# Rows for the scatter patch: stored and loaded back in one transfer, or gathered again in eight

## The chip, the cores and the metric

One core of one Trainium2 chip runs the whole program. The core has five engines with their own instruction streams: TensorE (PE), VectorE (DVE), ScalarE (ACT), GpSimd (POOL) and SyncE (SP), which here issues most of the DMAs. Sixteen DMA engines move data between HBM and the on-chip memory (SBUF). The metric is device time in microseconds, the median of several runs of the same program.

## The reference

The input `x` is 16 images of 128 channels by 16384 pixels in float32. One layer adds two residual branches.

```python
x = x + conv(ln_c(x), w)          # conv: gram = xf xf^T / N per image, y = gram xf, out = w y
t = tokens(x)                     # [16, 16384, 128]
logits = ln_t(t) @ gate_w.T + gate_b           # 64 experts
probs = softmax(logits, axis=tokens)
vals, idx = top_k(probs, 8)                    # 8 tokens for each expert and image
gathered = ln_t(t)[idx]                        # 64 * 8 rows an image
pooled = sum_k gathered * vals                 # one vector for each expert and image
h = gelu([pooled, 1] @ weight1)                # 64 experts, 128 -> 512
out = [h, 1] @ weight2                         # 512 -> 128
t = t.at[idx].add(out * vals)                  # scatter-add to the chosen tokens
x = image(t)
```

So out of 16384 tokens an image only the chosen ones (at most 512 rows, some chosen by several experts) are changed by the second branch. All other tokens pass from the first branch to the output, transposed.

## The kernel before, in words

An image is called a batch `b`, 0 to 15. It is cut in two halves and in 16 chunks (512 pixels of each half), so there are 256 chunks. For each half the kernel looks for the 8 best tokens of each expert, and thus holds 128 rows of partitions (64 experts x 2 halves) with `K = 8` slots each. `RU_all[:, b, k]` holds 128 row numbers for slot k; `R_all` and `W_all` hold the same numbers as floats and the weights, where a weight of zero marks a slot that was not among the best 8 of both halves.

**First stage** (a software pipeline over steps `t`, one chunk a step). SP loads a chunk of `x` (`load_x`, 512 KB, 21 buffers), PE transposes it, ACT copies it to token form (`Y`), DVE, POOL and ACT work out the norms, PE makes the Gram matrix and the convolution, DVE adds the residual, and SP stores the new tokens to `tok_scratch` in HBM (`store_tok`, 512 KB a chunk). Behind that run the logits, their best 8 per chunk, and for each finished batch the choice of the rows over several steps. Then POOL fetches the chosen rows of the batch from `tok_scratch` into the tile `G` (128 partitions x 8 slots x 128 channels, 512 KB) with eight indirect DMAs (`gather`, L410, one a step), DVE takes their statistics (L750, in step `taken_at(b)`), POOL works out their scale and multiplies `G` by it in place (`weights`, `weigh`, L423, from the next step on), and PE sums them into `pooled` (`pool_rows`, L924). The next batch's gathers into `G` wait for that. For the last batch the steps follow each other with nothing between, because all 256 chunks are done by then.

**Expert stage.** SP streams the weights of 64 experts in 16 groups of 2 MB through 7 buffers, five of which were filled before; PE, ACT and DVE work through `up`, `turn`, `gelu`, `down` a group at a time, and SP stores each group's outputs (L314) and loads them all back at the end (`O2`). On DVE the first three batches' patch matrices are made at the same time (`patch_rows`). POOL meanwhile runs the 24 `gather_patch` DMAs of batches 0 to 2 (L450), once the last batch's `pool_rows` is done.

**Output stage.** For each batch the kernel adds `patch` to the chosen rows in HBM before it loads the tokens for the output:

- `gather_patch(b, k)` (POOL, L450) fetches the same rows as `gather` did a second time, without scale, into the tile `G2[b % 3]`, which is one of three pieces of SBUF (`G` itself, a piece of `Y`, a piece of `zT`).
- `patch_rows(b, part)` (DVE) compares the row numbers of the batch with each other, so that a row chosen several times gets the sum of all its weights in every copy; it needs the row numbers broadcast over partitions, which SP loads with `load_rb(b)` (L300). `patch(b)` (PE, L1012) multiplies by the expert outputs, and `patch_add(b)` (DVE, L808) adds the result to `G2[b % 3]`, behind a wait on `g_loaded`.
- `scatter_patch(b, k)` (POOL, L458) writes the 128 rows of slot k back to `tok_scratch`. Each waits until the slot before has landed. POOL runs them in the order of `w`: four times the pair of `scatter_patch(w, k)` and `scatter_patch(w - 1, 4 + k)`, and after each pair two gathers of batch `w + 1`.
- SP waits for all 8 scatters of a batch and then loads its tokens in four blocks of 2 MB (L326, 5 buffers), and after them `load_rb(b + 3)`. PE transposes the blocks (L1029), ACT (L597) and DVE (L859) copy them to two output buffers, ACT issues the 2 MB stores.

DMAs issued by SP stand in one queue, those of ACT in a second and POOL's in a third.

Of the kernel before, what the change touches and what calls it, by code (L numbers as in the profile page):

```python
# [5 lines left out]
B, C, N = 16, 128, 128 * 128  # L6
E, H, O, K = 64, 512, 128, 8
# [3 lines left out]
NCH = B * NG  # L11
RX = 21
RY = 21
# [23 lines left out]
def build(nc, x, conv_w, gate_w, gate_b, w1, w2, out):  # L37
    f32, u32 = mybir.dt.float32, mybir.dt.uint32
# [2 lines left out]
    tok = [nc.dram_tensor(f"tok_scratch{b}", (2, T, N // (2 * T), C), f32, kind="Internal").ap() for b in range(B)]  # L41
    tok_rows = [t.rearrange("h p t c -> (h p t) c") for t in tok]
    rowd = nc.dram_tensor("row_scratch", (B, 128, K), f32, kind="Internal").ap()
    eout = nc.dram_tensor("eout_scratch", (E, 32, O), f32, kind="Internal").ap()

    ctx = ExitStack()
    with ctx:
# [3 lines left out]
        def sem(name):  # L51
            return ctx.enter_context(nc.semaphore(name))
# [9 lines left out]
        G = sb("G", [128, K, 128])  # L62
# [47 lines left out]
        RU_all = sb("RU_all", [128, B, K], u32)  # L110
# [24 lines left out]
        G2 = [G, Yf[:, YE + 10624:YE + 11648].rearrange("p (k c) -> p k c", k=K), zT[:, 0, :, :]]  # L135
# [3 lines left out]
        tok_stored = [sem(f"tok_stored{s}") for s in range(RY)]  # L139
# [27 lines left out]
        em_ready = sem("em_ready")  # L167
        rows_ready = sem("rows_ready")
        rows_stored = sem("rows_stored")
        gathered = sem("gathered")  # L170
        last_gathered = [sem(f"last_gathered{q}") for q in range(K // 2)]
        u_step = sem("u_step")
# [2 lines left out]
        pool_rows_done = sem("pool_rows_done")  # L175
# [12 lines left out]
        g_loaded = [sem(f"g_loaded{s}") for s in range(3)]  # L188
        scattered = [sem(f"scattered{s}") for s in range(3)]
# [31 lines left out]
        def taken_at(b):  # L221

            return LATE_TAKEN.get(b, b * NG + TAKEN)
# [22 lines left out]
        @block.sync  # L246
        def _(sp):
            sp.dma_start(gram[:, :], conv_w).then_inc(s_small, 16)
            sp.dma_start(BT[0:E, :], gate_w).then_inc(s_small, 16)
            for h in range(2):  # L250
                sp.dma_start(gb[h * E:(h + 1) * E, :], gate_b.rearrange("(e a) -> e a", a=1)).then_inc(s_small, 16)

            def load_x(u):
                i, k = u // NG, u % NG
                src = x[i].rearrange("c (h n) -> c h n", h=2)
                sp.dma_start(X[:, u % RX, :, :], src[:, :, k * 512:(k + 1) * 512]).then_inc(x_loaded[u % RX], 16)

            def store_tok(a):
                i, k = a // NG, a % NG
                sp.dma_start(tok[i][:, :, 4 * k:4 * k + 4, :].rearrange("h p t c -> p h t c"),  # L260
                             Y[:, a % RY, :, :].rearrange("p (h t) c -> p h t c", h=2)).then_inc(tok_stored[a % RY], 16)

            def load_w(g):
                s = g % NS
                sp.dma_start(W1[s], w1[g * EQ:(g + 1) * EQ, 0:C, :].rearrange("e c h -> c e h")).then_inc(w_loaded[s], 16)
                sp.dma_start(W2[s].rearrange("p e a o -> p e (a o)"),
                             w2[g * EQ:(g + 1) * EQ, 0:H, :].rearrange("e (p a) o -> p e (a o)", a=HC)).then_inc(w_loaded[s], 16)

            for u in range(RX):
                load_x(u)  # L270
            for t in range(0, LAST + 1):
                if has_after(t):
                    sp.wait_ge(conv_done, 2 * t + 2)
                    if t + RX < NCH:
                        load_x(t + RX)
                    if t in (238, 242, 246, 250, 255):
                        load_w((238, 242, 246, 250, 255).index(t))
                    sp.wait_ge(x2T_ready, 2 * t + 2)
                    store_tok(t)
                b = at(t, PICK + 8)  # L280
                if b is not None and b < B - 1:
                    sp.wait_ge(rows_ready, b + 1)
                    sp.dma_start(rowd[b], R_all[:, b, :]).then_inc(rows_stored, 16)

            for s in range(RY):
                sp.wait_ge(tok_stored[s], 16 * ((NCH - 1 - s) // RY + 1))
            sp.wait_ge(z2_ready, 2 * NCH)
            sp.dma_start(W1b, w1[:, C, :]).then_inc(b_loaded, 16)
            for h in range(2):
                sp.dma_start(W2b[h * E:(h + 1) * E, :], w2[:, H, :]).then_inc(b_loaded, 16)  # L290
            for g in range(NW, NS):
                load_w(g)
            sp.wait_ge(rows_ready, B + 3)
            sp.dma_start(rowd[B - 1], R_all[:, B - 1, :]).then_inc(rows_stored, 16)

            def load_rb(b):
                if b >= 2:
                    sp.wait_ge(a_ready, b - 1)
                for h in range(2):
                    sp.dma_start(Rb[b % 2][h * E:(h + 1) * E, :],  # L300
                                 rowd[b, h * E:(h + 1) * E, :].rearrange("i g -> (i g)").unsqueeze(0).to_broadcast([E, E * K])
                                 ).then_inc(rb_loaded[b % 2], 16)

            sp.wait_ge(rows_stored, 16 * B)
            load_rb(0)
            load_rb(1)
            for g in range(NQ):
                if g + NS < NQ:
                    sp.wait_ge(down_done, g + 1)
                    load_w(g + NS)  # L310
                if g == 6:
                    load_rb(2)
                sp.wait_ge(o_ready, g + 1)
                sp.dma_start(eout[g * EQ:(g + 1) * EQ].rearrange("e b o -> (e b) o"), Osb[g % 2]).then_inc(o_stored[g % 2], 16)  # L314
            for s in range(2):
                sp.wait_ge(o_stored[s], 16 * (NQ // 2))
            for h in range(2):
                sp.dma_start(O2[h * E:(h + 1) * E], eout[:, 0:B, :]).then_inc(o2_loaded, 16)

            for b in range(B):  # L320
                sp.wait_ge(scattered[b % 3], 128 * (b // 3 + 1))
                for j in range(NJ):
                    n = b * NJ + j
                    if n >= NW:
                        sp.wait_ge(tr_done, 8 * (n - NW) + 8)
                    sp.dma_start(xin[n % NW], tok[b][:, :, j * (JT // T):(j + 1) * (JT // T), :].rearrange("h p t c -> p h t c")  # L326
                                 ).then_inc(blk_loaded[n % NW], 16)
                if b + 3 < B:
                    load_rb(b + 3)

        @block.gpsimd
        def _(pool):
# [86 lines left out]

            def weigh(b, part):  # L420

                for k in range(2 * part, 2 * part + 2):
                    ins = pool.tensor_scalar(G[:, k, :], G[:, k, :], rw[:, k:k + 1], 1.0, ALU.mult, ALU.mult)  # L423
                if part == 3:
                    ins.then_inc(u_ready, 1)
# [18 lines left out]
                        if t == fetched_at(b, k):  # L444
                            gather(b, k)

            def gather_patch(b, k):
                if b >= 3:
                    pool.wait_ge(scattered[b % 3], 128 * (b // 3))
                pool.indirect_dma_start(out=G2[b % 3][:, k, :], out_offset=None, in_=tok_rows[b][:, :],  # L450
                                        in_offset=bass.IndirectOffsetOnAxis(ap=RU_all[:, b, k:k + 1], axis=0)
                                        ).then_inc(g_loaded[b % 3], 16)

            def scatter_patch(b, k):
                if k == 0:
                    pool.wait_ge(g_added, b + 1)
# [2 lines left out]
                                        out_offset=bass.IndirectOffsetOnAxis(ap=RU_all[:, b, k:k + 1], axis=0),  # L459
                                        in_=G2[b % 3][:, k, :], in_offset=None).then_inc(scattered[b % 3], 16)  # L460

            pool.wait_ge(pool_rows_done, B)
            for s in range(RY):
                pool.wait_ge(tok_stored[s], 16 * ((NCH - 1 - s) // RY + 1))
            for b in range(3):
                for k in range(K):
                    gather_patch(b, k)
            for w in range(B + 1):
                for k in range(K // 2):
                    if w < B:  # L470
                        scatter_patch(w, k)
                    if w >= 1:
                        scatter_patch(w - 1, K // 2 + k)
                    if 3 <= w + 1 < B:
                        gather_patch(w + 1, 2 * k)
                        gather_patch(w + 1, 2 * k + 1)

        @block.scalar
        def _(act):
# [128 lines left out]
        def _(dve):  # L608
# [112 lines left out]
            for t in range(FIRST + 1, LAST + 1):  # L721
# [33 lines left out]
                for n, part in enumerate(parts):  # L755
                    b = at(t, PICK + n)
# [45 lines left out]
            def patch_add(b):  # L802

                dve.wait_ge(patch_done, b + 1)
                dve.wait_ge(g_loaded[b % 3], 128 * (b // 3 + 1))
                for q in range(2):
                    part = G2[b % 3][:, 4 * q:4 * q + 4, :]
                    ins = dve.tensor_tensor(part, bank[6 + q][:, :].rearrange("p (k c) -> p k c", k=4), part, ALU.add)  # L808
                ins.then_inc(g_added, 1)
# [245 lines left out]
```

## Time and profile before

| | |
|---|---|
| median of 3 runs | 2925.41 us (2921.63 to 2929.51) |
| profiled execution | 2922.07 us, span from first to last instruction 2920.3 us |
| busy | PE 2208.6 us (76%), DVE 2227.4 (76%), POOL 1796.1 (62%), ACT 1588.0 (54%) |
| moved by DMA | 606.00 MB, mean 208 GB/s |
| by queue, share of 16 engines | SP 43.0%, ACT 11.3%, POOL 2.6% |
| chain that ended last | POOL 24%, PE 22%, DMA 20%, ACT 19%, issue 10% |

The shares are means over stages that are limited by different things, so the busy times say little by themselves: they have to be read stage by stage. In the views below, L458 and so on are lines of the kernel; SPq, ACTq and POOLq are the queues in which an engine issues DMAs; a duration next to a DMA-issuing instruction is the time that it took to issue, not to move the data; and "landing" is the time from issue until the data is there and its semaphore is set.

### The profile page before, as it was taken

To read this page: it belongs to the slowest core of one execution; us is meant where nothing else is said; L and a number is where in the kernel's file an instruction comes from. 1 tells how busy PE (TensorE), PEld (TensorE's weight loads), DVE (VectorE), ACT (ScalarE), POOL (GpSimd) and SP (SyncE) were. 2 spreads that over 40 slices of the span, in tenths; PEclk is the share of its full clock that TensorE was granted. 3 is DMA by queue.
4 is the path that set the end of the run, shared out by engine and by line. 5 is a ranking of instruction groups with operands and counts; after the bars stand their busy time and mean duration, and the time that the engine had idled before them with its cause. 6 is when DMAs were issued, how large, how long until landed. Compare 5 with 4: busy or idle time off the path is not lost.

```text
span 2920.3 us, 57475 instructions
## 1 busy us (share of the span) xinstructions
PE 2208.6 (76%) x16934; PEld 1859.2 (64%) x16934; DVE 2227.4 (76%) x8402; ACT 1588.0 (54%) x4456; POOL 1796.1 (62%) x5628
## 2 busy tenths in 40 slices
PE   7989899989899898998989989866443445544445
PEld 6777777777777777777777777754233344544445
DVE  6889999999999999999999999976443445534432
ACT  6777777777777777777777777732211121211212
POOL 5666777777777777777777777787603443324410
PEclk9999999999999999999999999997776776767767
DMA  4444444444444444444444444343559999999999
GB/s 153 147 142 136 148 133 152 139 144 143 141 143 142 143 143 145 141 140 144 143 141 147 138 144 142 133 149 120 195 200 372 390 396 384 407 393 383 407 388 413
DMA packets 211529, 606.00 MB, mean 208 GB/s; under 512 B 20240, under 2 KB 22608, under 8 KB 178320
## 3 DMA queue, kind: packets, MB, share of 16 engines
q1 hardware_dynamic: 181520, 442.90, 43.0%
q10 hardware_dynamic: 17408, 134.22, 11.3%
q0 software_dynamic: 12288, 25.19, 2.6%
q8 instruction: 137, 2.24, 0.3%
q14 instruction: 176, 1.44, 0.2%
HBM read 324.31 MB, written 277.94 MB: 206 GB/s over the span
## 4 chain that ended last, share of the span: by engine, by line
POOL 24%; PE 22%; DMA 20%; ACT 19%; issue 10%; DVE 3%; SPq 2%; POOLq 0%; ACTq 0%; DVEq 0%
POOL z L398 12%; PE bank L916 9%; DMA Y<-row_scratch 8%; ACT bank L520 6%; PE bank L886 5%; DMA out_dram<-Y 5%; ACT zT L511 5%; ACT Y L489 5%; PE bank L878 2%; DMA tok_scratch<-G,RU_all 2%; POOL wk L387 2%; POOL pr L391 2%; ACT p L503 2%; POOL wk L386 2%; DMA tok_scratch<-zT,RU_all 2%
## 5 line engine op out<-in xcount | busy, mean ns | idle before, releaser
L398 POOL TENSOR_SCALAR z<-Y,pr 128x128 f32<-128x128 f32 x2048 | 733.3, 375 | 26.6 <-POOL pr L391 0.4
L511 ACT ACTIVATE zT<-Y,pr 128x128 f32<-128x128 f32 x1984 | 653.4, 393 | 13.5 <-POOL pr L391 13.3
L908 PE MATMUL bank<-zT 128*128 128x128 f32 x4096 | 560.8, 282 | 121.7 <-ACT zT L511 121.7
L638 DVE SCALAR_TENSOR_TENSOR Y<-bank,pr,Y 128x128 f32<-128x128 f32 x2048 | 571.0, 341 | 50.8 <-PE bank L878 40.3
L908 PEld LDWEIGHTS bank<-zT 128*128 128x128 f32 x4096 | 494.4, 192 | 168.4 <-ACT zT L511 168.4
L495 ACT ACTIVATE x2c<-bank 128x512 f32<-128x512 f32 x512 | 299.8, 586 | 482.6 <-PE bank L886 482.6
L1029 PE MATMUL bank<-ident,X 128*128 128x128 f32 x2048 | 297.6, 316 | 348.5 <-DVE Y L859 130.2
L1029 PEld LDWEIGHTS bank<-ident,X 128*128 128x128 f32 x2048 | 280.7, 166 | 365.4 <-DVE Y L859 133.4
L878 PE MATMUL bank<-BT,X 128*128 128x128 f32 x4096 | 505.5, 278 | 1.1 <-DVE Y L638 1.1
L878 PEld LDWEIGHTS bank<-BT,X 128*128 128x128 f32 x4096 | 484.4, 195 | 1.7 <-DVE Y L638 1.5
L597 ACT ACTIVATE Y<-bank 128x512 f32<-128x512 f32 x256 | 143.2, 599 | 608.7 <-PE bank L1029 390.9
L645 DVE BATCH_NORM_STATS2 st<-Y 128x6 f32<-128x128 f32 x2048 | 442.6, 279 | 9.3
L630 DVE BATCH_NORM_STATS2 st<-Y 128x6 f32<-128x128 f32 x2048 | 416.2, 276 | 4.2 <-ACT Y L489 4.2
L916 PE MATMUL bank<-x2c,gwT 128*64 128x512 f32 x1024 | 284.6, 628 | 118.7 <-ACT bank L520 117.8
L886 PEld LDWEIGHTS bank<-ident,z 128*128 128x128 f32 x2048 | 234.1, 144 | 214.4 <-POOL z L398 186.6
L859 DVE COPY Y<-bank 128x512 f32<-128x512 f32 x256 | 165.9, 687 | 212.6 <-PE bank L1029 103.0
L886 PE MATMUL bank<-ident,z 128*128 128x128 f32 x2048 | 327.6, 286 | 0.0
L894 PE MATMUL bank<-ident,X 128*128 128x128 f32 x2048 | 306.2, 274 | 2.4 <-ACT Y L489 1.3
L489 ACT ACTIVATE Y<-bank 128x512 f32<-128x512 f32 x512 | 300.2, 586 | 11.8 <-PE bank L894 10.0
L386 POOL TENSOR_TENSOR wk<-p 128x16 f32<-128x16 f32 (+1 forms) x275 | 59.2, 215 | 304.5 <-ACT p L503 304.5
L894 PEld LDWEIGHTS bank<-ident,X 128*128 128x128 f32 x2048 | 240.8, 142 | 3.8 <-ACT Y L489 1.7
L660 DVE MAX8 cand<-bank 128x8 f32<-128x512 f32 x256 | 176.5, 690 | 83.6 <-PE bank L916 83.5
(134 smaller groups left out, 2363.9 us busy)
## 6 DMA issues: line engine op xcount, KB each, us to landing
X<-in_x_dram SPq DMA_DIRECT2D x256, 512.0 KB, 4.1
tok_scratch<-Y SPq DMA_DIRECT2D x256, 512.0 KB, 3.2
X<-tok_scratch SPq DMA_DIRECT2D x64, 2048.0 KB, 17.9
out_dram<-Y ACTq DMA_DIRECT2D x64, 2048.0 KB
X<-in_L_ffn_weight_dram SPq DMA_DIRECT2D x24, 1024.0 KB, 11.6
Y<-in_L_ffn_weight_dram SPq DMA_DIRECT2D x8, 1024.0 KB, 11.5
Y<-row_scratch SPq DMA_DIRECT2D x32, 128.0 KB, 28.7
G<-tok_scratch,RU_all POOLq DMA_INDIRECT x176, 3.7
```

The lines of the kernel that those rows point to most:

```text
L398: ins = pool.tensor_scalar(z2[:, (2 * a + h) % 3, i % 4, :], Y[:, a % RY, i, :], pr[:, a % RP, 8 + i:9 + i], 1.0, ALU.mult, ALU.mult)
L489: act.activation(Y[:, u % RY, 4 * h:4 * h + 4, :].rearrange("p t c -> p (t c)"), XT[h][:, :], ACT.Copy).then_inc(xT_copied, 1)
L511: ins = act.activation(zT[:, w % 2, 4 * h + i, :], Y[:, w % RY, 4 * h + i, :], ACT.Copy, scale=pr[:, t % RP, 4 * h + i:4 * h + i + 1])
L630: ins = dve.bn_stats(st[:, t % 2, i, :], Y[:, u % RY, i, :])
L638: ins = dve.scalar_tensor_tensor(tile, bank[h][:, (i % 4) * 128:(i % 4 + 1) * 128], pr[:, (a - 18) % RP, i:i + 1], tile, ALU.mult, ALU.add)
L645: ins = dve.bn_stats(st[:, a % 2, 8 + i, :], Y[:, a % RY, i, :])
L878: ins = pe.matmul(bank[h][:, i * 128:(i + 1) * 128], X[:, a % RX, h, i * 128:(i + 1) * 128], BT[:, :], start=True, stop=True)
L886: ins = pe.transpose(TC[h][:, i * 128:(i + 1) * 128], z2[:, (2 * a + h) % 3, i, :], ident[:, :])
L894: ins = pe.transpose(XT[h][:, i * 128:(i + 1) * 128], X[:, u % RX, h, i * 128:(i + 1) * 128], ident[:, :])
L908: ins = pe.matmul(GM[:, 0:128], z, z, start=(v % NG == 0 and i == 0), stop=(v % NG == NG - 1 and i == 7))
L916: ins = pe.matmul(LG[h * E:(h + 1) * E, :], gwT[:, :], x2c[:, h, :], start=True, stop=True)
L1029: ins = pe.transpose(bank[m % TB][:, i * 128:(i + 1) * 128], xin[n % NW][:, q // 4, (q % 4) * 4 + i, :], ident[:, :])
```

## The change

The rows that `gather` put into `G` in the first stage are stored to a scratch tensor in HBM before POOL multiplies them in place, with one DMA of 512 KB a batch on SP's queue (`keep_rows`). `weigh` waits for that store. In place of the 8 indirect DMAs of `gather_patch`, SP loads the rows back with one DMA of 512 KB a batch (`load_kept`): those of batches 0 to 2 after the last batch's `pool_rows` and ahead of the expert loop, those of the others behind `load_rb(b + 3)` in the output loop. POOL keeps the scatters alone. SP's first two `load_rb` stand behind the wait for the last store.

```diff
+    kept = nc.dram_tensor("kept_scratch", (B, 128, K * C), f32, kind="Internal").ap()
...
+            def keep_rows(b):
+
+                if b < B - 1:
+                    sp.wait_ge(gathered, 128 * (b + 1))
+                else:
+                    for q in range(K // 2):
+                        sp.wait_ge(last_gathered[q], 32)
+                sp.dma_start(kept[b], G[:, :, :].rearrange("p k c -> p (k c)")).then_inc(rows_kept, 16)
+
             for u in range(RX):
                 load_x(u)
             for t in range(0, LAST + 1):
...
                     sp.dma_start(rowd[b], R_all[:, b, :]).then_inc(rows_stored, 16)
+                for b in range(B):
+                    if t == taken_at(b) and b < B - 1:
+                        keep_rows(b)
...
             sp.dma_start(rowd[B - 1], R_all[:, B - 1, :]).then_inc(rows_stored, 16)
+            keep_rows(B - 1)
...
+            def load_kept(b):
+
+                if b >= 3:
+                    sp.wait_ge(scattered[b % 3], 128 * (b // 3))
+                sp.dma_start(G2[b % 3].rearrange("p k c -> p (k c)"), kept[b]).then_inc(g_loaded[b % 3], 16)
+
             sp.wait_ge(rows_stored, 16 * B)
+            sp.wait_ge(rows_kept, 16 * B)
             load_rb(0)
             load_rb(1)
+            sp.wait_ge(pool_rows_done, B)
+            for b in range(3):
+                load_kept(b)
             for g in range(NQ):
...
                 if b + 3 < B:
                     load_rb(b + 3)
+                    load_kept(b + 3)
...
             def weigh(b, part):
 
+                pool.wait_ge(rows_kept, 16 * (b + 1))
...
-            def gather_patch(b, k):
-                if b >= 3:
-                    pool.wait_ge(scattered[b % 3], 128 * (b // 3))
-                pool.indirect_dma_start(out=G2[b % 3][:, k, :], out_offset=None, in_=tok_rows[b][:, :],
-                                        in_offset=bass.IndirectOffsetOnAxis(ap=RU_all[:, b, k:k + 1], axis=0)
-                                        ).then_inc(g_loaded[b % 3], 16)
-
...
-            pool.wait_ge(pool_rows_done, B)
-            for s in range(RY):
-                pool.wait_ge(tok_stored[s], 16 * ((NCH - 1 - s) // RY + 1))
-            for b in range(3):
-                for k in range(K):
-                    gather_patch(b, k)
             for w in range(B + 1):
                 for k in range(K // 2):
                     if w < B:
                         scatter_patch(w, k)
                     if w >= 1:
                         scatter_patch(w - 1, K // 2 + k)
-                    if 3 <= w + 1 < B:
-                        gather_patch(w + 1, 2 * k)
-                        gather_patch(w + 1, 2 * k + 1)
...
                 dve.wait_ge(patch_done, b + 1)
-                dve.wait_ge(g_loaded[b % 3], 128 * (b // 3 + 1))
+                dve.wait_ge(g_loaded[b % 3], 16 * (b // 3 + 1))
```

## Rows read from the trace of the kernel before

**Rows 1.** The page's slices: GB/s moved by DMA, 40 equal slices.

```profile
GB/s 153 147 142 136 148 133 152 139 144 143 141 143 142 143 143 145 141 140 144 143 141 147 138 144 142 133 149 120 195 200 372 390 396 384 407 393 383 407 388 413
```

**Rows 2.** Busy time by stretch: PE, PEld, DVE, ACT, POOL; PE clock, DMA share, GB/s.

```profile
2197.00:2920.00 723.00, 341.51 (x2464) 320.30 (x2464) 300.37 (x501) 143.22 (x256) 222.07 (x220) 0.71 0.98 397
```

**Rows 3.** DMA queues from 2250 to 2900 us: packets, MB, share of 16 engines.

```profile
q1 hardware_dynamic: 17214, 121.10, 45.8%
q0 software_dynamic: 6528, 13.38, 5.8%
```

**Rows 4.** Chain of waits in order of time: start us, us, what.

```profile
2439.63 1.30 DVE Y L808 x2
...
2469.73 1.39 SPq L326
...
2474.60 30.09 DMA Y<-row_scratch
...
2533.91 1.30 DVE G L808 x2
```

**Rows 5.** By line: landing of SP's token stores (L260); a semaphore wait of SP (L287).

```profile
DMA to landing us min/median/max: 2.7/3.2/8.0
...
L287 SPq EVENT_SEMAPHORE  x1: 28/28/28, 2048.8 to 2048.8; - x1
```

**Rows 6.** POOL in order of time, a middle batch; the page's landing of gathers.

```profile
989.33 1.02 POOL L410 DMA_INDIRECT G<-tok_scratch,RU_all  x1 [0.16 <-issue]
...
1004.72 0.72 POOL L423 TENSOR_SCALAR G<-G,rw 128x128 f32<-128x128 f32 x2
...
G<-tok_scratch,RU_all POOLq DMA_INDIRECT x176, 3.7
```

**Rows 7.** DVE and POOL in order of time, the last batch.

```profile
2072.86 0.49 DVE L750 BATCH_NORM_STATS2 st<-G 128x6 f32<-128x128 f32 x2 [0.93 <-DMA G<-tok_scratch,RU_all]
...
2077.50 3.23 POOL L423 TENSOR_SCALAR G<-G,rw 128x128 f32<-128x128 f32 x8
...
2092.65 1.46 DVE L783 TENSOR_SCALAR Y<-Y,R_all,W_all 128x512 f32<-128x512 f32 x3
```

**Rows 8.** First patch gather, the stretch's busy time, SP's next weight load.

```profile
2085.18 1.01 POOL L450 DMA_INDIRECT G<-tok_scratch,RU_all  x1 [4.45 <-PE bank L925]
...
2084.00:2088.00 4.00, 3.48 (x21) 1.80 (x24) 0.42 (x1) 1.56 (x2) 2.21 (x3) 0.50 0.06 18
...
2093.07 0.37 SPq L265 DMA_DIRECT2D X<-in_L_ffn_weight_dram  x1
```

**Rows 9.** DMA queues from 2096 to 2150 us, POOL's queue.

```profile
q0 software_dynamic: 576, 1.18, 6.1%
```

**Rows 10.** Chain of waits in the expert stage.

```profile
2110.62 12.61 DMA eout_scratch<-Y
```

**Rows 11.** POOL in order of time: scatters of batch 8, then of batch 15.

```profile
2473.74 1.09 POOL L458 DMA_INDIRECT tok_scratch<-zT,RU_all  x1 [6.96 <-DVE zT L808]
...
2479.45 1.00 POOL L458 DMA_INDIRECT tok_scratch<-zT,RU_all  x1 [0.78 <-DMA tok_scratch<-zT,RU_all]
...
2809.55 1.00 POOL L458 DMA_INDIRECT tok_scratch<-G,RU_all  x1 [32.88 <-DVE G L808]
...
2816.04 0.97 POOL L458 DMA_INDIRECT tok_scratch<-G,RU_all  x1 [4.21 <-DMA tok_scratch<-G,RU_all]
```

**Rows 12.** DVE in order of time: patch_add of batches 7, 8 and 14.

```profile
2439.63 1.29 DVE L808 TENSOR_TENSOR Y<-bank,Y 128x512 f32<-128x512 f32 x2 [3.84 <-PE bank L1012]
...
2472.18 1.29 DVE L808 TENSOR_TENSOR zT<-bank,zT 128x512 f32<-128x512 f32 x2 [4.55 <-DMA zT<-tok_scratch,RU_all]
...
2751.44 1.29 DVE L808 TENSOR_TENSOR zT<-bank,zT 128x512 f32<-128x512 f32 x2 [9.95 <-DMA zT<-tok_scratch,RU_all]
```

**Rows 13.** Busy time in two windows of 3 us, columns as in rows 2.

```profile
2440.00:2443.00 3.00, 3.00 (x22) 3.00 (x21) 2.63 (x6) 1.30 (x3) 1.49 (x2) 0.74 1.00 421
...
2455.00:2458.00 3.00, 3.00 (x16) 3.00 (x15) 2.93 (x6) 1.19 (x2) 2.39 (x3) 0.50 0.60 242
```

More of the change, by code:

```diff
@@ L169, in build @@
         rows_stored = sem("rows_stored")
+        rows_kept = sem("rows_kept")
         gathered = sem("gathered")
```

## The prediction

> **What bounds the kernel now.** I read the page's slices first, then the busy time by stretch. The kernel has three stages: up to slice 27 (about 1970 us) the DMA engines move about 143 GB/s; slices 27 to 29 hold the tail of the first stage and the expert stage; from slice 30 on about 390 GB/s flow [rows 1]. In this last stage, the output, the DMA share is 0.98 at 397 GB/s, while PE is busy for 342 of 723 us and POOL for 222 [rows 2]. SP's loads (q1) take 45.8% of the 16 engines over 650 us of it, POOL's gathers and scatters (q0) 5.8% [rows 3]; the rest are output stores.
>
> A full DMA system can still be slowed by the order of its work, so I read the chain of waits next. It repeats every two batches [rows 4]: patch_add of an odd-numbered batch (7, at 2439.63), four rounds of scatters until SP may load the tokens of the batch before (2469.73), a row_scratch load that stands behind 8 MB of token loads in SP's queue (2474.60, 30.09 us), blocks and output stores, and the next odd patch_add (9, at 2533.91). So the period is a sum of DMA latencies: 30 us of scatters, 35 us from SP's release to the landing of the rows at 2504.7, 29 us of blocks and stores. An even batch's patch_add runs in between and is not on this chain.
>
> **Part 1: the store of G in the first stage.** SP stores 512 KB once a batch, 16 times. The nearest row is the token store, of the same size and direction: landing 2.7/3.2/8.0 us (least/median/most) [rows 5]. In a middle batch the last gather is issued at 989.33 and its kind lands after 3.7 us, so by 993.0; the weighing, which now waits for the store, begins at 1004.72 [rows 6]. That leaves 11.7 us for a store of 3.2, at worst 8.0: cost 0, hidden behind POOL's variance, root and scale work. Behind SP's own wait for the gather stand the next X load and token store; X is loaded 21 chunks ahead, so a delay of the gather's 3.7 us costs 0. POOL gets 64 wait instructions; one that was satisfied took 28 ns on SP [rows 5], so 0 to 1.8 us in all, and I take 0, since POOL waits for others at the start of each step.
>
> The last batch is the tight one. Its last gather has landed when DVE reads it at 2072.86, and the weighing starts at 2077.50 [rows 7]: 4.6 us of cover. With some 0.4 us for SP's issue the store lands 3.6 us after the gather: hidden, with 1.0 us to spare. At the worst landing it would cost 8.4 - 4.6 = 3.8 us. I take 0, by the median. load_rb(0) and load_rb(1) move behind this store, to about 2077; DVE first uses their rows at 2092.65 [rows 7], so 0.
>
> **Part 2: the first three patches.** 24 gathers go out of POOL from 2085.18 on, each about 1.25 us after the last [rows 8]. Instead SP issues three loads at about 2085, when the last weighed rows have been multiplied. The DMA engines are nearly idle there, share 0.06 at 18 GB/s in 2084 to 2088, and SP's next weight load is at 2093.07, when down_done lets it go [rows 8]; 1.6 MB at 380 GB/s take 4.1 us and some 3 us of landing, so they are out of the way. What is removed lay in the worst place: from 2096 to 2150, the full stretch of the weight loads, the gathers took 6.1% of 54 us, that is 3.3 us [rows 9], and the chain runs through a store of expert outputs that needs 12.61 us behind the weights in SP's queue [rows 10]. Taking that work out shortens the stage by 3.3 us if all is on the chain, by 0 if the gathers only filled gaps between weight loads; I take **3 us**, the end on the side of the chain.
>
> **Part 3: the output stage.** 104 gathers of 64 KB go (13 batches of 8), 13 loads of 512 KB come. The bytes are the same, 6.8 MB. By bytes alone the gain is small: q0 moved 13.38 MB in 5.8% of 650 us, 355 GB/s; q1 121.10 MB in 45.8%, 407 GB/s [rows 3]. 6.8 MB cost 19.2 us at the first rate and 16.7 at the second: **2.5 us**, the lower end.
>
> But the chain pays for bytes where they lie. The 8 gathers that POOL issues beside the scatters of an even batch run inside the 30 us in which the row load waits for its turn: those scatters begin at 2473.74 [rows 11], the row load at 2474.60 [rows 4]. 8 x 65.5 KB at the 397 GB/s of the stage are 1.3 us. The load that replaces them is issued behind a row load, not ahead of it, and drains into the stretch of blocks and stores. There are 7 such sets (beside the scatters of batches 2, 4 to 14): 7 x 1.3 = 9 us. The 6 others run among the scatter rounds that are on the chain. Would those be shorter without them? A round with gathers lasts 2479.45 - 2473.74 = 5.7 us; the last batch has none between its scatters, and its first round lasts 2816.04 - 2809.55 = 6.5 us [rows 11]. So the landing of a scatter sets the round, not POOL's gathers: 0. The upper end allows 1 us for each of the 6: 9 + 6 = 15 us. I take **8 us**, close to the chain's 9, with 1 us given back because new loads stand ahead of some token loads.
>
> Waits of DVE for gathers vanish too, ahead of 6 even patch_adds, but they are worth less than they look: an odd patch_add waits 3.84 us for PE's patch all the same, so of 4.55 us for batch 8 and 9.95 for batch 14 the gather's part is 0.7 and 6.1 [rows 12]. They are not on the chain, so I count 0 and name them below as the way to a larger gain. Will the new load be late instead? It lands about 1.3 us after the row load ahead of it, near 2506; its patch_add is that of 2533.91 [rows 4]: 28 us of slack.
>
> **The sum.** 0 - 3 - 8 = -11 us. The profiled execution took 2922.07 us (a span of 2920.3 and 1.8 around it), so 2911.1 against its own time; it lies 3.3 us below the median of the runs, 2925.41, which gives **2914.4**. The bounds: -15 - 3.3 = -18 us (2907) and -2.5 + 0 + 3.8 + 1.8 = +3 us (2928).
>
> **Rivals.** *Bytes only.* If the engines are simply full, moving bytes from one stretch to another gains nothing, and only the better rate counts: -3 - 2.5 = -5.5 us, 2920. For it: the share of 0.98 [rows 2]. Against it: the rate falls to 242 GB/s in a window in which SP waits for scatters and stands at 421 in another [rows 13], so order does cost something. The Trainium skill, "DMA: Bandwidth & Descriptors", section "Issuing engines are not separate DMA queues", holds that transfers started by any engine end on the same 16 engines and interleave there, so that the choice of issuer saves only the issuing; taken as the whole truth it gives this rival's time. The trace agrees in that both queues' packets share the 16 engines; it does not show that their order is without effect.
>
> *The even batches come free.* With their gather waits gone, even batches scatter earlier, and SP's second set of loads starts before the first has drained. If that filled every gap, the 287 MB of the stage would go at the 421 GB/s of the good window [rows 13]: 682 us instead of 723, -41, with part 2 -44: 2881. Against it: the chain does not pass through the even patch_adds.
>
> *Slower: SP's queue becomes the bound.* Each new load stands in SP's queue ahead of the next batch's first token block. If the loads never ran dry, each of 16 batches would start 1.3 us later, and the row load behind it: +21 us, with part 2 +18, 2943. It decides from the point at which a new load is still moving when SP issues the next token load. The trace speaks against it for every other batch: the 242 GB/s of 2455 to 2458 are a stretch in which SP's loads have drained and the next wait for scatters until 2469.73 [rows 4, 13].
>
> *The store is not hidden.* If the last batch's store takes its longest landing, 3.8 us, and the waits 1.8, the sum is -5.4, 2920: the change does what it says at half its gain.
>
> **Chances.** Forecast 0.55, bytes only 0.22, even batches 0.10, slower 0.08, store not hidden 0.05. A measurement of this kernel can tell about 0.3%, 8.8 us, from no change: the line for faster is 2916.6. The forecast's own range, 2905 to 2920, has a fifth above it. So faster 0.45 + 0.10 = 0.55, same 0.10 + 0.22 + 0.05 = 0.37, slower 0.08. The range of 8 in 10 leaves out the slower rival and most of the even batches' gain: 2898 to 2926.
>
> **What would show it.** Right: no POOL work between the last weighing and the first scatter, three SP loads near 2085, weight loads that end some 3 us earlier after the same start; the row load of the chain landing after 29 us instead of 30; rounds of about 6 us as before; patch_add waiting only for PE. Wrong: POOL waiting ahead of the last weighing (part 1), weights ending when they did (part 2), the same time from one odd patch_add to the next (bytes only), or patch_add waiting for the new load (slower).

## The result and the profile after

The changed kernel takes 2901.9 us (median of 4 runs, 2899.38 to 2905.99) against 2926.15 us (4 runs, 2921.63 to 2929.51): ratio 0.9919, 95% interval 0.9901 to 0.9937, or 24 us. In a second session it was 2913.0 against 2933.9: ratio 0.9930 (0.9916 to 0.9943), 21 us. The forecast had the sign and a range that holds the time, but a gain of 11 us: less than half of the 24 us, and about half of the 21.

In the profiled executions the stretches compare as follows. The first stage varies by up to 11 us from run to run (from its first gather to its last 1748 to 1759 us in the profiles of this case), so the parts are read from the last gather on.

| stretch | before | after | difference | forecast |
|---|---|---|---|---|
| last gather issued to last weighing (the store, part 1) | 7.1 us | 7.1 us | 0 | 0 |
| last gather to first scatter (the first three patches, part 2) | 106.8 | 103.1 | -3.7 | -3 |
| first scatter to the patch_add of batch 15 (part 3) | 630.8 | 615.7 | -15.1 | -8 |
| that patch_add to the end | 112.3 | 111.3 | -1.0 | 0 |

SP and POOL in order of time at the end of the first stage, changed kernel:

```profile
2074.11 0.94 POOL L436 DMA_INDIRECT G<-tok_scratch,RU_all  x1 [0.30 <-issue]
2081.24 3.24 POOL L450 TENSOR_SCALAR G<-G,rw 128x128 f32<-128x128 f32 x8
...
2076.66 0.34 SPq L278 DMA_DIRECT2D kept_scratch<-G  x1
2088.68 0.33 SPq L323 DMA_DIRECT2D G<-kept_scratch  x1
2089.05 0.43 SPq L323 DMA_DIRECT2D Y<-kept_scratch  x1
2089.52 0.43 SPq L323 DMA_DIRECT2D zT<-kept_scratch  x1
2096.38 0.38 SPq L267 DMA_DIRECT2D X<-in_L_ffn_weight_dram  x1
```

The store goes out 2.5 us after the last gather's issue and the weighing begins 7.13 us after it, as before ([rows 7]: 2077.50, with that gather at 2070.37). The three loads are 7 us ahead of the next weight load, about as read from [rows 8].

The output stage between the patch_adds of batches 3 and 15 (six periods of two batches): first before, then after. Columns as in [rows 2].

```profile
2257.86:2807.98 550.12, 261.95 (x1921) 244.65 (x1921) 248.81 (x421) 107.93 (x192) 195.54 (x192) 0.71 0.98 393
```

```profile
2256.79:2792.89 536.10, 262.03 (x1922) 245.13 (x1922) 248.86 (x420) 106.31 (x192) 95.95 (x96) 0.70 1.00 405
```

393 GB/s times 550.1 us and 405 GB/s times 536.1 us are 216 and 217 MB: about as many bytes in less time. A period went from 91.7 to 89.35 us.

DVE's patch_add by line in the changed kernel: what ended its waits. And one pair of batches (5 and 6): the even patch_add, its scatter, SP's two sets of token loads.

```profile
L819 DVE TENSOR_TENSOR G<-bank,G x12: 680/686/693, 2175.6 to 2793.5; 128x512 f32<-128x512 f32 x12
...
PE bank L1023: 59.3, 16
...
2373.90 1.29 DVE L819 TENSOR_TENSOR G<-bank,G 128x512 f32<-128x512 f32 x2 [3.84 <-PE bank L1023]
2375.47 1.06 POOL L478 DMA_INDIRECT tok_scratch<-G,RU_all  x1 [7.41 <-DVE G L819]
2371.43 3.95 SPq L351 DMA_DIRECT2D X<-tok_scratch  x4
2404.08 0.88 SPq L351 DMA_DIRECT2D X<-tok_scratch  x2
```

The same pair before:

```profile
2381.33 1.29 DVE L808 TENSOR_TENSOR G<-bank,G 128x512 f32<-128x512 f32 x2 [8.44 <-DMA G<-tok_scratch,RU_all]
2382.90 1.09 POOL L458 DMA_INDIRECT tok_scratch<-G,RU_all  x1 [8.94 <-DVE G L808]
2374.58 4.66 SPq L326 DMA_DIRECT2D X<-tok_scratch  x4
2410.17 0.88 SPq L326 DMA_DIRECT2D X<-tok_scratch  x2
```

All waits for gathers are gone; the even patch_add comes 2.5 us after SP's first set instead of 6.8 us, and the second set 32.65 us after the first instead of 35.59. Over the six periods the second set follows after 30.5 us, before after 33.7. At that place the DMA engines used to run dry. Windows of 4 us that begin 32 us after SP's first set, in the first five periods; before, then after:

```profile
2315.66:2319.66 4.00, 0.00 (x0) 0.00 (x0) 1.68 (x4) 0.00 (x0) 0.00 (x0) 0.50 0.61 164
2406.58:2410.58 4.00, 0.00 (x0) 0.00 (x0) 0.62 (x1) 0.00 (x0) 2.93 (x3) 0.50 0.46 153
2501.32:2505.32 4.00, 0.00 (x0) 0.00 (x0) 0.60 (x2) 0.00 (x0) 0.00 (x0) 0.50 1.04 356
2590.46:2594.46 4.00, 0.00 (x0) 0.00 (x0) 0.65 (x2) 0.00 (x0) 0.08 (x1) 0.50 0.49 163
2685.14:2689.14 4.00, 0.00 (x0) 0.00 (x0) 0.67 (x2) 0.00 (x0) 0.00 (x0) 0.50 0.95 278
```

```profile
2316.68:2320.68 4.00, 0.58 (x3) 0.59 (x4) 3.39 (x7) 0.00 (x0) 0.00 (x0) 0.50 1.00 416
2403.43:2407.43 4.00, 0.00 (x0) 0.00 (x0) 1.39 (x4) 0.00 (x0) 0.00 (x0) 0.50 1.00 304
2494.11:2498.11 4.00, 0.87 (x4) 0.87 (x5) 3.68 (x7) 0.00 (x0) 0.00 (x0) 0.50 1.03 424
2581.64:2585.64 4.00, 0.00 (x0) 0.00 (x0) 1.70 (x4) 0.00 (x0) 0.00 (x0) 0.50 1.03 362
2675.19:2679.19 4.00, 3.35 (x16) 3.35 (x17) 3.95 (x7) 0.60 (x1) 0.00 (x0) 0.50 1.02 424
```

The means are 223 and 386 GB/s. A second, flatter dip lies ahead of SP's next first set, and the 242 GB/s of [rows 13] belong to it: from 76 to 84 us behind a first set the engines moved 343 GB/s before and 401 after.

On the chain of waits the gain has one place. SP's release and the landing of the row load behind it, for the rows of batch 9, first before, then after:

```profile
2469.32 1.80 SPq L326 DMA_DIRECT2D X<-tok_scratch  x2
2504.72 1.46 DVE L783 TENSOR_SCALAR Y<-Y,R_all,W_all 128x512 f32<-128x512 f32 x3 [17.04 <-DMA Y<-row_scratch]
...
2462.11 4.09 SPq L351 DMA_DIRECT2D X<-tok_scratch  x4
2494.40 1.46 DVE L794 TENSOR_SCALAR Y<-Y,R_all,W_all 128x512 f32<-128x512 f32 x3 [14.77 <-DMA Y<-row_scratch]
```

Over the six periods the chain was 27.0 us from the odd patch_add to SP's release, 35.2 to the landing of the rows and 29.4 to the next odd patch_add. It is now 26.9, 33.0 and 29.5: the whole 2.3 us lie in the wait for the row load.

The dips suggested a theory, **release**: late gathers delay the even patch_adds, those the even scatters, those SP's second set, and the engines run dry ahead of it. Against it stood the forecast's own reason, **window** (gathers in the way of the row load), and its rivals.

### The profile page after: what moved, and what is told of

Its sections match the earlier page's. It is cut to its first block, busy times and chain, and to the rows that moved or that the text cites. A ratio compares the mean times of both kernels' runs of the same rounds, so it can differ in the third digit from the quotient of the medians.

```text
span 2904.2 us, 57387 instructions
## 1 busy us (share of the span) xinstructions
PE 2219.8 (76%) x16934; PEld 1871.3 (64%) x16934; DVE 2228.9 (77%) x8402; ACT 1587.6 (55%) x4456; POOL 1660.9 (57%) x5500
## 4 chain that ended last, share of the span: by engine, by line
PE 23%; POOL 23%; DMA 20%; ACT 20%; issue 10%; DVE 3%; SPq 1%; POOLq 0%; ACTq 0%; DVEq 0%
POOL z L424 12%; PE bank L927 9%; DMA Y<-row_scratch 7%; ACT bank L531 6%; PE bank L897 5%; ACT zT L522 5%; DMA out_dram<-Y 5%; ACT Y L500 5%; DMA tok_scratch<-G,RU_all 2%; PE bank L889 2%; POOL wk L413 2%; DMA tok_scratch<-Y,RU_all 2%; POOL pr L417 2%; ACT p L514 2%; POOL wk L412 2%
```

## The experiments

The first four leave the stores as they are and choose, per batch, between the load and the old gathers. Where a kernel keeps gathers, POOL issues them in their old places.

```diff
+KEPT = [0, 1, 2]            # e1;  e4: 3 to 15;  e2: 0 to 2 and even;  e3: 0 to 2 and odd;  e9: none
...
-                load_kept(b)
+                if b in KEPT:
+                    load_kept(b)
...
+            def gather_patch(b, k):
+                if b in KEPT:
+                    return
```

**e1, the first three alone.** 

> Stores of all batches stay; only batches 0 to 2 are loaded back (ahead of the expert loop), batches 3 to 15 are gathered by POOL in the output stage as before. From the two traces: last gather of the first stage to first scatter 3.7 us shorter after the change, last odd patch_add of the chain 15 us sooner in the output stage. If the parts add up: 2926 - 4 = 2922, the output stage as long as before. If the stores in the first stage cost something that the traces hide in the scatter between runs, 2924 or more; if the first three loads are worth more than read (they also leave POOL idle), 2916 or less.

**e4, all but the first three.** 

> The other half: batches 0 to 2 are gathered by POOL in the expert stage as before, batches 3 to 15 are loaded back by SP in the output stage. If the parts add up: 2926 - 16 to 20 = 2906 to 2910, with the odd patch_adds of the chain 89.4 us a pair apart (before 91.7) and the weight loads ending as late as before.

Measured: e1 0.9997 (0.9988 to 1.0006), e4 0.9944 (0.9930 to 0.9957), 16 us. e4 is what the traces say of the output stage, with 89.2 us a period. e1 is a miss: its trace has the shorter expert stage (103.4 us from last gather to first scatter), but the whole time hardly moves; in that trace the output stage is 3.6 us longer than before.

**e2, even batches loaded back, odd ones gathered.** 

> Batches 0 to 2 and the even ones from 4 on are loaded back by SP; the odd ones from 3 on are gathered by POOL as before, beside the scatters of the even batches, which is the stretch in which the row load of the chain stands behind token loads. Theory window (bytes in the way of the row load cost the time): the row load lands as late as before, 35 us after SP's release, 91 to 92 us a pair, 2926 - 4 = 2922. Rival waits (DVE's waits for gathers ahead of even patch_adds cost the time; they are gone here): 89.4 us a pair, 2902 to 2905. Rival bytes (each gather set costs the same wherever it lies): 6 of 13 sets saved, 2926 - 4 - 8 = 2914.

**e3, the mirror.** 

> The mirror: batches 0 to 2 and the odd ones are loaded back by SP; the even ones from 4 on are gathered by POOL as before, beside the scatters that are on the chain, and DVE may wait for them ahead of even patch_adds. Theory window: row load 33 us after SP's release, 89 to 90 us a pair, 2902 to 2906. Rival waits: 91 to 92 us a pair, 2922. Rival bytes: 7 of 13 sets saved, 2926 - 4 - 9 = 2913.

Measured: e2 0.9930 (0.9917 to 0.9944), e3 0.9992 (0.9983 to 1.0001). The patch_add of batch 6 in e2:

```profile
2373.91 1.29 DVE L844 TENSOR_TENSOR G<-bank,G 128x512 f32<-128x512 f32 x2 [3.84 <-PE bank L1048]
```

and in e3:

```profile
2390.87 1.29 DVE L844 TENSOR_TENSOR G<-bank,G 128x512 f32<-128x512 f32 x2 [8.39 <-DMA G<-tok_scratch,RU_all]
```

This settles most of it. The gathers of the odd batches, which lie beside the row load of the chain and made up the forecast's 9 us, cost nothing by themselves: with them in place the whole gain is there (e2), and without them the row load lands 35.1 us after SP's release, as before (e3). The gathers of the even batches carry the whole cost. Window falls as the reason, and so does bytes only, by which each set would cost the same.

The bytes that moved between SP's release and the landing of the rows fit that. POOL's queue moved 1.14 MB there before, and 0.64 MB in e3. But the output stores moved 3.6 MB before and 4.05 MB in e3: where the second set is late, more stores fall into this window and fill the place that the gathers left. (That they are the stores of the late set's blocks is my reading; the byte counts do not tell.) In the changed kernel POOL's queue moved 0.52 MB and the stores 3.34. In e2 the gathers are there (1.05 MB) and the row load does land later, after 34.6 us, by about the forecast's 1.3; but the other two parts of its chain are shorter (25.9 and 28.8 us), and the period comes to the same 89.3 us.

**e9, the stores alone.** 

> The 16 stores of G and POOL's waits for them, and SP's load_rb behind the last store; nothing is loaded back, all patches are gathered as before. If the stores are hidden, as read: the time of the kernel before within 3 us (ratio 0.999 to 1.001). If they cost some us that the gain of the first three loads hid in the run that loads only those: 2 to 4 us slower than before (1.001 and more), and the expert stage's gain of 3.5 us is real.

Measured: 0.9998 (0.9989 to 1.0007). The stores of the first stage and POOL's waits for them are hidden.

**e10, the kernel before with its gathers sooner.** One edit of the kernel before:

```diff
                     if 3 <= w + 1 < B:
-                        gather_patch(w + 1, 2 * k)
-                        gather_patch(w + 1, 2 * k + 1)
+                        for q in ((0, 1, 2), (3, 4, 5), (6, 7), ())[k]:
+                            gather_patch(w + 1, q)
```

> The kernel before, with the same gathers on the same queue; only their places among the scatter pairs change, 3, 3, 2 and 0 behind the four pairs of a batch in place of 2 each, so that the last lands about 6 us sooner. Theory release (even patch_adds wait for late gathers, their scatters release SP's second set of token loads too late, and the DMA engines run dry ahead of it): even patch_adds wait for PE alone, 27 to 29 us after the odd ones in place of 31 to 34, the dip of 223 GB/s some 32 us after SP's first release fills, 89 to 90 us a pair, 2926 level minus 10 to 16 us (ratio 0.9945 to 0.9965). Rival traffic (taking the gathers out of POOL's queue and its stretch is what counts): as before, 0.999 to 1.001.

Measured: 0.9976 (0.9967 to 0.9985), 7 us: a third of the change's gain without a byte or a queue changed, less than expected. Even patch_adds wait for PE alone and come 27.7 us after the odd ones (before 32.7), the second set follows the first after 28.4 us, and the windows of the dip carry 395 GB/s. But POOL now issues three gathers behind a pair of scatters, in order of time:

```profile
2443.36 1.06 POOL L458 DMA_INDIRECT tok_scratch<-Y,RU_all  x1 [41.03 <-DVE Y L808]
2444.73 0.97 POOL L458 DMA_INDIRECT tok_scratch<-G,RU_all  x1 [0.31 <-issue]
2446.00 0.98 POOL L450 DMA_INDIRECT zT<-tok_scratch,RU_all  x1 [0.30 <-issue]
2447.29 1.22 POOL L450 DMA_INDIRECT zT<-tok_scratch,RU_all  x1 [0.30 <-issue]
2448.81 0.94 POOL L450 DMA_INDIRECT zT<-tok_scratch,RU_all  x1 [0.30 <-issue]
2450.06 1.00 POOL L458 DMA_INDIRECT tok_scratch<-Y,RU_all  x1 [0.30 <-issue]
```

The first two rounds are now as long as POOL needs to issue them (6.7 and 7.1 us here, and the next scatter waits for issue, not for a landing; before 6.7 and 6.5), and the third takes 7.8 us where it took 5.6. So the stretch from an odd patch_add to SP's release grew from 27.0 to 28.8 us: 1.8 us a period given back by the edit itself. The loss has moved with it: from 68 to 76 us behind SP's first set, ahead of the next one, the engines moved 344 GB/s, before 401. So e10 shows that the lateness costs, but not that it is the whole of the gain.

**e11, the changed kernel held back.** POOL fills an unused tile five times between an even batch's patch_add and its scatters; no DMA is added.

```diff
+                if w >= 4 and w % 2 == 0 and w < B:
+                    pool.wait_ge(g_added, w + 1)
+                    for q in range(5):
+                        pool.memset(spare[:, :, :], 0.0).then_inc(held, 1)
+                        pool.wait_ge(held, 5 * (w // 2 - 2) + q + 1)
```

> The changed kernel, with POOL held for 4 to 5 us by fills of an unused tile between an even batch's patch_add and its first scatter (batches 4 to 14); no DMA is added. Theory release: SP's second set is released 4 to 5 us later, the dip comes back, 91 to 92 us a pair, so 10 to 15 us of the change's gain are lost (ratio to before 0.995 to 0.9975). Rival traffic: the gain stays, 0.991 to 0.993.

Measured: 1.0032 (1.0020 to 1.0044): not part of the gain but all of it is gone, and 9 us more. POOL in order of time:

```profile
2382.23 4.99 POOL L489 MEMSET Y<- 128x1024 f32 x5 [13.48 <-DVE G L827]
2387.49 0.97 POOL L480 DMA_INDIRECT tok_scratch<-G,RU_all  x1 [0.28 <-POOL Y L489]
```

That is far more than the 10 to 15 us expected. 5.0 us of POOL time in six places cost some 30 us by the ratios (1.0032 against 0.9930), and 27 us between the two patch_adds in the traces: nearly all of it. The second set follows after 38.1 us, later than in the kernel before (33.7), and a period takes 93.9 us. The dips are back, with 252 GB/s from 36 to 44 us behind SP's first set, and 4.9 MB of output stores now fall into the row load's window. DVE is not slowed by the fills (248.5 us busy in this stretch, 248.9 without them). An engine that is busy for 22% of this stage stands on the path by its place.

**e5, the load on POOL's queue, early, in the old stretch.**

```diff
-                    load_kept(b + 3)
...
+                    if k == 0 and 3 <= w + 1 < B:
+                        pool.wait_ge(scattered[(w + 1) % 3], 128 * ((w + 1) // 3))
+                        pool.dma_start(G2[(w + 1) % 3].rearrange("p k c -> p (k c)"), kept[w + 1]
+                                       ).then_inc(g_loaded[(w + 1) % 3], 16)
```

> The changed kernel, with the loads of batches 3 to 15 issued by POOL on its own queue, one plain DMA of 512 KB behind the first pair of scatters of the batch before, so in the stretch in which the gathers lay. Theory release (late data for even patch_adds): one early transfer lands 10 to 15 us before the patch_add needs it, nothing waits for it, the gain stays: 0.991 to 0.994. Rival traffic (the stretch and POOL's queue matter): bytes are back where they were, half or more of the gain is lost, 0.996 to 1.0.

**e6, rows of 512 bytes on SP's queue.**

```diff
-    kept = nc.dram_tensor("kept_scratch", (B, 128, K * C), f32, kind="Internal").ap()
+    kept = nc.dram_tensor("kept_scratch", (B, K, 128, C), f32, kind="Internal").ap()
```

> The changed kernel, with the kept rows laid out slot by slot, so that the store and the load move rows of 512 bytes as the gathers did, in one DMA each on SP's queue. By the prediction's rates, 407 against 355 GB/s, the 13 loads of the output stage cost 2.5 us more and the stores nothing: 0.0008 above the changed kernel, which can hardly be told. If small rows in SP's queue hold up the token loads behind them, 5 us and more (0.002).

**e0, the changed kernel beside them.** 

> The changed kernel once more, on the chip and in the session of the three runs beside it, as their yardstick; ratio to before 0.990 to 0.994. Against the runs in which only batches 3 to 15 are loaded back (0.9944) it gives what the first three loads are worth in this company: 0 if their 3.5 us in the expert stage are lost again as they were alone, 0.0012 if they last.

Measured: e0 0.9930 (0.9916 to 0.9943), e5 0.9946 (0.9933 to 0.9960), e6 0.9942 (0.9929 to 0.9956). e5 lies between its two expectations, nearer to release: with every byte back in POOL's queue and in the old stretch 16 of 21 us stay, because nothing waits for an early transfer (second set after 29.7 us); the other 5 us would be what the stretch costs, but the intervals overlap. e6 is 0.0012 above e0, which can't be told from nothing. e0 against e4 gives the first three loads 0.0014, 4 us, as the trace has it; these intervals overlap too.

**e8, rows ahead of the tokens.** If the loop through the row load is the limit, the row load should not stand behind 8 MB. In the changed kernel:

```diff
                 sp.wait_ge(scattered[b % 3], 128 * (b // 3 + 1))
+                if b + 3 < B:
+                    load_rb(b + 3)
+                    load_kept(b + 3)
                 for j in range(NJ):
...
-                if b + 3 < B:
-                    load_rb(b + 3)
-                    load_kept(b + 3)
```

> The changed kernel, with load_rb(b + 3) and load_kept(b + 3) ahead of the four token loads of batch b in SP's queue instead of behind them. The row load then lands 5 to 8 us after SP's release instead of 33, DVE's stall of 15 to 19 us a pair for it goes, and if bytes are all that is left, a pair takes 36.2 MB at 421 to 428 GB/s, 85 to 86 us: 20 to 28 us below the changed kernel (ratio to before 0.981 to 0.985). If the loop closes on another wait (output stores, scatters), no gain over the changed kernel (0.991 to 0.993).

**e13, the same move of load_rb in the kernel before.** 

> The kernel before, gathers and all, with load_rb(b + 3) ahead of the token loads of batch b in SP's queue. With the row load no longer behind 8 MB, the loop of two batches is broken, and patch_adds have slack: if the gathers cost only through that loop, nearly all of the gain of rows first with kept loads (0.9866) is here too, 0.986 to 0.989, and the change is worth 0 to 3 us on top; if the gathers cost by themselves, 0.993 to 0.995.

Measured: e8 0.9866 (0.9851 to 0.9881), 39 us below the kernel before and the fastest here; e13 0.9900 (0.9885 to 0.9915). The output stage between the patch_adds of batches 3 and 15, e8:

```profile
2240.67:2765.74 525.07, 292.19 (x1921) 274.86 (x1922) 252.47 (x421) 109.69 (x192) 95.81 (x96) 0.76 1.01 417
```

and e13:

```profile
2255.82:2776.12 520.30, 301.88 (x1922) 285.71 (x1923) 255.91 (x421) 112.43 (x192) 194.40 (x192) 0.75 1.01 416
```

With the rows first the gathers no longer cost anything in this stretch (416 against 417 GB/s), and patch_adds wait for PE alone in both. e8's lead of 0.0034 is 10 us; 4 us of it are the expert stage in the traces (102.5 against 106.6 us from last gather to first scatter), the other 6 are within what the two intervals leave open, and in the traces e13's stretch is the shorter one (520.3 against 525.1 us). e8 falls short of its expectation by some 5 us.

The runs that keep SP's order, in one table, sorted by the second set. The means are over the periods between the patch_adds of batches 3 and 15; the row load is timed from SP's first set to its landing; the rate is that of the windows view.

| kernel | second set after first | row load after first | GB/s | us a period | ratio to before |
|---|---|---|---|---|---|
| e11 held back | 38.1 us | 36.8 us | 383 | 93.9 | 1.0032 |
| e3 even ones gathered | 34.4 | 35.1 | 392 | 91.8 | 0.9992 |
| e9 stores only | 33.9 | 35.5 | 389 | 92.5 | 0.9998 |
| before | 33.7 | 35.2 | 393 | 91.7 | 1 |
| e1 first three loaded | 32.2 | 34.3 | 393 | 92.1 | 0.9997 |
| e6 rows of 512 bytes | 30.8 | 33.9 | 402 | 90.1 | 0.9942 |
| e0 changed, again | 30.7 | 33.7 | 406 | 89.3 | 0.9930 |
| changed (first profile) | 30.5 | 33.0 | 405 | 89.35 | 0.9919 |
| e4 all but the first three | 30.4 | 33.3 | 407 | 89.2 | 0.9944 |
| e5 POOL's queue | 29.7 | 34.9 | 402 | 90.0 | 0.9946 |
| e2 odd ones gathered | 29.6 | 34.6 | 406 | 89.3 | 0.9930 |
| e10 gathers sooner (longer scatter rounds) | 28.4 | 33.7 | 397 | 91.4 | 0.9976 |

Before, e1 and e9 have the same output stage, and their periods differ by up to 0.8 us; a period from one trace is good to about that. Those of the changed kernel, e0 and e4 are 89.2 to 89.35 us.

## Why the prediction was wrong

**Part 1** was right: cost 0, by the trace (7.1 us in both) and by e9. **Part 2** was right in the trace, -3.7 us for -3, with the cover that was named (idle engines at 2085). It stands in all fourteen profiles: 102.5 to 103.9 us with the three loads, 106.4 to 107.3 with the gathers. Whether it lasts to the end of the kernel is open: alone it gave 0.0003 (e1), beside the rest 0.0014 (e0 against e4), both inside the intervals.

**Part 3** failed, and at two steps. The first is "They are not on the chain, so I count 0" of the waits for gathers ahead of even patch_adds. They are what the output stage lost: a period shrank by 2.3 us with the change and is 2.5 us shorter in e2 than in e3, and e11, which makes the even scatters late without adding a DMA, loses the gain and more. The chain of waits [rows 4] passes through the row load and does not name what shares the engines with it: in the runs with a late second set, more output stores. The stage is full of bytes, and what counts is each gap in which the engines have too little to move. A period moves 36.0 MB before (393 GB/s times 91.7 us) and 36.2 MB after. At 428 GB/s, the rate of the best windows of the profiles, that is 84 to 85 us, so by this estimate 7.5 us a period were lost before, 4.8 after, and 2.2 with the rows first.

The second failed step is the "7 x 1.3 = 9 us" of gathers inside the row load's wait: e2 keeps these gathers and the gain, e3 drops them and gains nothing. The forecast looked at the right wait, which did become 2.3 us shorter, and it priced the gathers' bytes there rightly; but taking them out is worth nothing while late output stores take their place. So 8 us were forecast for a reason that does not hold, and 15 to 16 came for another. The time lies below the bounds of the sum (2907 to 2928) and below the forecast's own range (2905 to 2920). Only the range of 8 in 10 holds it, which leaves room for a part of the even batches' gain: that is luck, and no merit of the sum.

What held in part 3: the scatter rounds do not shorten without gathers (27.0 us from an odd patch_add to SP's release before, 26.9 after), the new load is not late (DVE waits for PE alone), and neither the slower rival nor the unhidden store came.

**The rivals.** "The even batches come free" was the mechanism, at 0.10 and with too high a price: not every gap closes, so a period shrank by 2.3 us, not by the 5 that its 41 us make of eight periods. The row that spoke for it was shown, 242 GB/s in [rows 13], and was used only against bytes only. "Bytes only" named the right limit, and was wrong in that order does not matter: the bytes stayed and the gaps went. The section "Issuing engines are not separate DMA queues" of the Trainium skill's page "DMA: Bandwidth & Descriptors" says that DMAs run on the same 16 engines and interleave there whichever engine started them, so that starting them from several saves only the time of starting them. It is borne out as far as e5 goes: 16 of 21 us stay when the load moves to POOL's queue, so most of the gain is not one of the queue.

## What to carry to other kernels

In a stage that DMA fills to 98%, don't ask only what the chain of waits runs through. Work out the bytes of a period, divide by the best rate that the same trace shows, and look for the windows in which the rest is lost; then ask of each wait that a change removes whether it releases the next transfers ahead of such a window. And where a small transfer stands in one queue behind megabytes that don't need it, move it ahead: here that one edit was worth more than the change itself (e13, 0.9900 against 0.9930).

## What the runs showed of the hardware that was not expected

Rows of 512 bytes in one DMA of SP's queue cost no more than rows of 4 KB as far as this case can tell (e6, 0.9942 against 0.9930, intervals overlapping), although POOL's gathers and scatters of 512 bytes ran at 355 GB/s of engine time against 407 [rows 3]. A scatter of 64 KB lands 5.9 us after its issue in the full stage of the changed kernel (median), against 2.2 us ahead of it, at 2177 to 2185 us; and the stretch of four rounds of scatters is as long with gathers around them as without (27.0 and 26.9 us). And POOL issued a plain DMA of 512 KB in 0.57 us, where each indirect one of 64 KB took it about 1.0 us (e5, POOL in order of time):

```profile
2348.69 0.97 POOL L479 DMA_INDIRECT tok_scratch<-Y,RU_all  x1 [0.30 <-issue]
2349.66 0.57 POOL L491 DMA_DIRECT2D G<-kept_scratch  x1
```
